# One register a tile, routing batch by batch, and 1/sqrt by Newton steps on VectorE

### Which function is being tuned?

```python
def _layernorm(x, axis=-1, eps=1e-05):
    m = jnp.mean(x, axis=axis, keepdims=True)
    v = jnp.var(x, axis=axis, keepdims=True)
    return (x - m) / jnp.sqrt(v + eps)

# _L0_attn_ref, for each sequence
    q, k = relu(q), relu(k)                      # 4 heads of 32
    v = concatenate([v, ones])
    vk = jnp.einsum('bhdn,bhne->bhde', v, k)
    out = jnp.einsum('bhde,bhen->bhdn', vk, q)
    out = out[:, :, :-1] / (out[:, :, -1:] + EPS)
    return out @ W_proj.T + b_proj

# _L0_ffn_ref
    scores = x @ gate_w.T
    mult1, mult2, idx = _sparse_mixer_top2(scores, JITTER_EPS)
    for e in range(E):
        w_tok = mult1 * (idx[:, 0] == e) + mult2 * (idx[:, 1] == e)
        h = jax.nn.silu(x @ w1[e].T) * (x @ w3[e].T)
        out = out + w_tok[:, None] * (h @ w2[e].T)

    x = x + 0.5 * _L0_ffn_ref(_layernorm(x), ...)
    x = x + _L0_attn_ref(_layernorm(x), ...)
    x = x + 0.5 * _L0_ffn_ref(_layernorm(x), ...)
```

### Which lines change?

- A region of the sorted buffer is now 4096 rows (a power of two) for each expert, so the expert is the first row shifted right by 12: SyncE reads one register a tile. The weights of the first four tiles are issued before the first wait for scattered rows.
- The second layer's routing takes one batch at a time (before: groups of 2, 1, 2, 1, 1, 1), with one more check of the tile tables; the batches' `START` steps and the second layer's `STEP0` are moved.
- The 1/sqrt of the normalisations inside the weave (16 of 24) leaves GpSimd for VectorE: a first guess by shift and integer arithmetic and three Newton steps, eleven operations on 128x2.
- At the start VectorE routes the first batch before it takes the statistics of the last three.

```diff
 BL = NB // NL
-GROUPS = ((1, 2, 2, 3), (2, 1, 2, 1, 1, 1))
+GROUPS = ((1, 2, 2, 3), (1,) * NB)
 TG = 3 * TPB
 TPE = T // P
 NS = (K * T + E * (P - 1)) // P
 ALWAYS = NS - 2
-REG = T + P
+REG_BITS = 12
+REG = 1 << REG_BITS
 SPARE = NS - K * T // P
-XROWS = E * REG + SPARE * P
+SPARE_AT = T + 2 * P
+XROWS = E * REG
+assert SPARE_AT + SPARE * P <= REG
 YROWS = K * T + (E + SPARE) * P
...
-CHECKS = tuple(tuple((m, full_after(m)) for m in ms) for ms in ((3, 4, 5), (3, 5, 6, 7)))
+CHECKS = tuple(tuple((m, full_after(m)) for m in ms) for ms in ((3, 4, 5), (3, 4, 5, 6, 7)))
 EARLY = tuple(c[-1][1] for c in CHECKS)
...
-STEP0 = (4, 45)
-START = (56, 59, 62, 66, 72, 80, 88, 97)
+STEP0 = (4, 44)
+START = (54, 57, 60, 63, 74, 82, 90, 98)
 WOVEN = GROUPS[0][-1]
...
             def spare_pads():
                 sp.wait_ge(consts_ready, 3)
                 for f in range(2):
-                    sp.dma_start(sorted_rows[f][E * REG:XROWS, :].rearrange("(n p) r -> p n r", p=P),
+                    sp.dma_start(sorted_rows[f][SPARE_AT:SPARE_AT + SPARE * P, :].rearrange("(n p) r -> p n r", p=P),
                                  pad_rows[:, E:E + SPARE, :]).then_inc(pads_written, 16)
-            def load_tile(f, c):
-                s = c % RING
+            rows_at = {}
+            def load_weights(f, c):
                 first_of = (0,) + tuple(n for _, n in CHECKS[f])
                 if c in first_of:
                     sp.wait_ge(tables_ready[f], first_of.index(c) + 1)
                 w = c % WR
-                e = nc.sync.value_load(tile_tab[0:1, f, 0, c:c + 1], min_val=0, max_val=E - 1)
-                at = nc.sync.value_load(tile_tab[0:1, f, 1, c:c + 1], min_val=0, max_val=XROWS - P)
+                rows_at[f, c] = nc.sync.value_load(tile_tab[0:1, f, 1, c:c + 1], min_val=0, max_val=XROWS - P)
                 if c >= WR:
                     sp.wait_ge(up_ps_ready[f], c - WR + 1)
                 if f == 0 and c == 0:
                     sp.wait_ge(w13_all_loaded, 32)
-                sp.dma_start(w13[f][:, w:w + 1, :, :], w13_all[:, bass.ds(e, 1), :, :]).then_inc(w13_loaded[f][w], 16)
+                sp.dma_start(w13[f][:, w:w + 1, :, :], w13_all[:, bass.ds((rows_at[f, c] >> REG_BITS).with_bounds(min_val=0, max_val=E - 1), 1), :, :])\
+                    .then_inc(w13_loaded[f][w], 16)
+            def load_rows(f, c):
+                s = c % RING
                 if c == 0:
                     for b in range(CHECKS[f][0][0]):
                         sp.wait_ge(rows_scattered[f][b], 16 * K * TPB)
...
                     sp.wait_ge(y_scattered[f][s], 16 * (c // RING))
-                sp.dma_start(xg[f][:, s, :], sorted_rows[f][bass.ds(at, P), :]).then_inc(xg_loaded[f][s], 16)
+                sp.dma_start(xg[f][:, s, :], sorted_rows[f][bass.ds(rows_at[f, c], P), :]).then_inc(xg_loaded[f][s], 16)
+            def load_tile(f, c):
+                load_weights(f, c)
+                load_rows(f, c)
             def all_scattered(f):
...
                 sp.dma_start(out[:, TPB * b:TPB * (b + 1), :], X[:, TPB * b:TPB * (b + 1), :]).then_inc(out_stored, 16)
             def step(f, c, half):
-                if half == 0 and 0 <= c + AHEAD < ALWAYS:
+                if half == 0 and c == -AHEAD:
+                    for i in range(AHEAD):
+                        load_weights(f, i)
+                if half == 0 and 0 <= c + AHEAD < AHEAD:
+                    load_rows(f, c + AHEAD)
+                if half == 0 and AHEAD <= c + AHEAD < ALWAYS:
                     load_tile(f, c + AHEAD)
                 if c == ALWAYS - AHEAD and half == 1:
                     alone(sp, f, lambda i: load_tile(f, i))
...
                     in_=y[f][:, s, :], in_offset=None).then_inc(y_scattered[f][s], 16)
-            def batch_rstd(b):
-                pool.wait_ge(var_ready, NL + b + 1)
-                rstd_of(slice(TPB * b, TPB * (b + 1)), var_eps, rstd, rstd_ready)
-            def batch_rstd2(b):
-                pool.wait_ge(var2_ready, b + 1)
-                rstd_of(slice(TPB * b, TPB * (b + 1)), var_eps2, rstd2, rstd2_ready)
             def x_and_bias(b):
...
                   (scatter_group(3), 20), (scatter_group(2), 19), (scatter_group(1), 18), (scatter_group(0), 17),
-                  (batch_rstd, 9), (x_and_bias, 2), (batch_rstd2, 1))
+                  (x_and_bias, 2))
         @block.scalar
...
                 stats_of(span(b), stats2, mv2, var_eps2, var2_ready)
+            def newton(s, ve, r, ready):
+                v.tensor_scalar(guess[:].bitcast(I32), ve[:, s].bitcast(I32), 1, None, ALU.logical_shift_right)\
+                    .then_inc(dve_own, 1)
+                dve.wait_ge(dve_own, own.next())
+                v.tensor_scalar(r[:, s].bitcast(I32), guess[:].bitcast(I32), -1, 0x5f3759df, ALU.mult, ALU.add)\
+                    .then_inc(dve_own, 1)
+                for i in range(3):
+                    dve.wait_ge(dve_own, own.next())
+                    v.tensor_tensor(guess[:], r[:, s], r[:, s], ALU.mult).then_inc(dve_own, 1)
+                    dve.wait_ge(dve_own, own.next())
+                    v.scalar_tensor_tensor(correction[:], guess[:], -0.5, ve[:, s], ALU.mult, ALU.mult).then_inc(dve_own, 1)
+                    dve.wait_ge(dve_own, own.next())
+                    v.scalar_tensor_tensor(r[:, s], correction[:], 1.5, r[:, s], ALU.add, ALU.mult)\
+                        .then_inc(ready if i == 2 else dve_own, 1)
+            def x2_rstd(b):
+                dve.wait_ge(var2_ready, b + 1)
+                newton(span(b), var_eps2, rstd2, rstd2_ready)
+            def x3_rstd(b):
+                dve.wait_ge(var_ready, NL + b + 1)
+                newton(span(b), var_eps, rstd, rstd_ready)
             def x2_shift(b):
...
                 dve.wait_ge(rstd_ready, n + 1)
                 shift_of(slice(TL * n, TL * (n + 1)), mv, rstd, shift, shift_ready)
-            for n in range(NL):
+            load_stats(0)
+            for n in range(1, 5):
                 load_stats(n)
-                if n:
-                    load_shift(n - 1)
-            load_shift(NL - 1)
+                load_shift(n - 1)
             route_top(0, 0)
             route_choose(0, 0)
+            load_shift(4)
             route_count(0, 0)
             place_rows(0, 0)
             place_sums(0, 0)
             slot_rows(0, 0)
+            for n in range(5, NL):
+                load_stats(n)
+                if n > 5:
+                    load_shift(n - 1)
+            load_shift(NL - 1)
             for b in (2, 4):
                 route_top(b, 0)
                 route_choose(b, 0)
...
                   (route_choose, 14), (route_count, 14), (route_top, 13),
-                  (x3_shift, 10), (x3_stats, 9), (x3, 8), (att_den, 6), (att_div, 6), (kv_mask, 5),
-                  (x2_shift, 2), (x2_stats, 1), (y_sum, 0), (x_and_experts, 0))
+                  (x3_shift, 10), (x3_stats, 9), (x3_rstd, 9), (x3, 8), (att_den, 6), (att_div, 6), (kv_mask, 5),
+                  (x2_shift, 2), (x2_stats, 1), (x2_rstd, 1), (y_sum, 0), (x_and_experts, 0))
             for b in range(len(OUT_STEP), NB):
```

More of the change, by code:

```diff
@@ L157, in build @@
         shift = sb("shift", [P, NT])
+        guess = sb("guess", [P, TPB])
+        correction = sb("correction", [P, TPB])
         stats2 = sb("stats2", [P, NT, 6])
@@ L528, in _ @@
                        allow_small_or_imprecise_dtypes=True)
-            g.iota(spare_row[:], [[P, NS]], base=E * REG - (NS - SPARE) * P, channel_multiplier=0,
+            g.iota(spare_row[:], [[P, NS]], base=SPARE_AT - (NS - SPARE) * P, channel_multiplier=0,
                    allow_small_or_imprecise_dtypes=True).then_inc(consts_ready, 1)
@@ L703, in write_pad @@
                     act.wait_ge(consts_ready, 3)
-                first = nc.scalar.value_load(pad_tab[0:1, f, e:e + 1], min_val=0, max_val=E * REG - P)
+                first = nc.scalar.value_load(pad_tab[0:1, f, e:e + 1], min_val=0, max_val=XROWS - P)
                 nc.scalar.dma_start(sorted_rows[f][bass.ds(first, P), :], pad_rows[:, e, :]).then_inc(pads_written, 16)
```

### What does the profiler show before the change?

How to read it: one execution, slowest core, us unless ns; L and a number is a source line. 1 busy time by engine, 2 the same in 40 slices (tenths; PEclk the granted TensorE clock), 3 DMA queues, 4 the chain that set the end, 5 groups by cost and what they waited for, 6 DMA issues and landing times.

```text
span 347.2 us, 7853 instructions
## 1 busy us (share of the span) xinstructions
PE 276.1 (80%) x2250; PEld 259.6 (75%) x2250; DVE 151.1 (44%) x675; ACT 137.4 (40%) x370; POOL 160.8 (46%) x200
## 2 busy tenths in 40 slices
PE   1761897998989969978891477999999999997930
PEld 1550797898989969978781366898999999997930
DVE  7887333122222164546863356474554222221351
ACT  5740332343434435654540324445353444443410
POOL 6577677542323333442377405765646333332330
PEclk9999999999999999999998569999999999999995
DMA  6992699865665677633013433266667666656763
GB/s 168 394 405 94 237 222 295 274 226 182 224 228 203 216 236 233 212 106 114 9 47 116 158 107 129 80 207 219 219 211 261 233 209 229 223 182 213 240 200 107
DMA packets 43449, 68.27 MB, mean 197 GB/s; under 512 B 5616, under 2 KB 29552, under 8 KB 43280
## 3 DMA queue, kind: packets, MB, share of 16 engines
q1 hardware_dynamic: 36688, 57.58, 48.8%
q0 software_dynamic: 4416, 9.12, 8.0%
q10 hardware_dynamic: 2304, 1.07, 1.1%
HBM read 16.79 MB, written 12.15 MB: 83 GB/s over the span
## 4 chain that ended last, share of the span: by engine, by line
PE 30%; SPq 26%; issue 14%; POOL 11%; DVE 9%; DMA 5%; ACT 4%; ACTq 0%; POOLq 0%; DVEq 0%
PE bank L1231 15%; SPq L397 9%; POOL sorted_rows L488 7%; PE bank L1241 6%; SPq L417 6%; SPq L403 5%; SPq L398 5%; DMA xg<-sorted_rows 2%; POOL rstd L481 2%; PE bank L1282 2%; DMA Y<-results 2%; POOL results L495 2%; ACT xrow L592 1%; PE bank L1297 1%; DVE stats L724 1%
## 5 line engine op out<-in xcount | busy, mean ns | idle before, releaser
L1231 PE MATMUL bank<-xT,w 128*128 128x128 f32 x1184 | 151.1, 282 | 2.9 <-DVE hT L933 1.7
L1231 PEld LDWEIGHTS bank<-xT,w 128*128 128x128 f32 x1184 | 143.2, 197 | 5.1 <-DVE hT L933 2.4
L495 POOL DMA_INDIRECT results<-y,xg x74 | 72.2, 976 | 102.4 <-ACT y L648 96.3
L933 DVE TENSOR_TENSOR hT<-bank,silu 128x512 f32<-128x512 f32 x74 | 51.0, 689 | 114.0 <-PE bank L1231 107.2
L1241 PE MATMUL bank<-w_sb,hT 128*128 x592 | 79.8, 278 | 1.1 <-ACT y L648 1.1
L488 POOL DMA_INDIRECT sorted_rows<-xrow,slot x64 | 62.1, 971 | 37.5 <-DVE slot L835 17.9
L1241 PEld LDWEIGHTS bank<-w_sb,hT 128*128 128x128 f32 x592 | 72.1, 192 | 2.8 <-issue 1.5
L579 ACT ACTIVATE silu<-bank 128x512 f32<-128x512 f32 x74 | 44.1, 596 | 38.7 <-PE bank L1231 38.0
L648 ACT ACTIVATE y<-bank,xg 128x128 f32<-128x128 f32 x74 | 27.1, 367 | 40.6 <-PE bank L1241 37.8
L579 ACT ACTIVATE xT<-bank 128x128 f32<-128x128 f32 x74 | 20.5, 277 | 53.2 <-PE bank L1213 52.2
L481 POOL TENSOR_TENSOR rstd<-var_eps,minus_half 128x2 f32<-128x2 f32 x24 | 17.0, 710 | 32.3 <-DVE var_eps L731 31.9
(11 more groups left out here) (134 smaller groups left out, 226.7 us busy)
## 6 DMA issues: line engine op xcount, KB each, us to landing
w<-w_all SPq DMA_DIRECT2D x74, 512.0 KB, 3.5
xg<-sorted_rows SPq DMA_DIRECT2D x74, 65.0 KB, 2.8
w_all<-w_in SPq DMA_DIRECT2D x2, 2048.0 KB, 11.5
Y<-results SPq DMA_DIRECT2D x16, 256.0 KB, 3.6
w_sb<-w_in SPq DMA_DIRECT2D x1, 2048.0 KB
results<-y,xg POOLq DMA_INDIRECT x74, 3.1
sorted_rows<-pad_rows ACTq DMA_DIRECT2D x16, 65.0 KB
X<-x_in SPq DMA_DIRECT2D x8, 128.0 KB, 2.8
```

The costliest lines, as they stand in the source:

```text
L495: g.indirect_dma_start(out=results[f], out_offset=bass.IndirectOffsetOnAxis(ap=xg[f][:, s, C:C + 1].bitcast(I32), axis=0), in_=y[f][:, s, ...
L933: v.tensor_tensor(hT[:, c % PR, :], up_ps[:], silu[:, c % PR, :], ALU.mult).then_inc(hT_ready[f], 1)
L1231: last = mm(ps[:, cols], w13[f][:, c % WR, i, cols], xT[:, c % PR, :], start=True, stop=True)
```

### How long did it take before?

| | before |
|---|---|
| median of 3 runs | 352.22 us (348.52 to 353.44) |
| profiled execution | 349.09 us, span 347.2 us |
| TensorE matmul busy | 276.1 us (80%) |
| VectorE busy | 151.1 us (44%) |
| ScalarE busy | 137.4 us (40%) |
| GpSimd busy | 160.8 us (46%) |
| TensorE matmul busy, 75 to 117 us | 39.69 of 42 us |
| TensorE matmul busy, 160 to 195 us | 19.96 of 35 us |
| TensorE matmul busy, 236 to 290 us | 52.65 of 54 us |
| chain that ended last | PE 30%, SyncE's queue 26%, issue 14%, GpSimd 11%, VectorE 9% |

### What was predicted before the run?

SyncE's queue was taken to pace the first expert stage, then TensorE, with a hole between stages where batch steps follow one another; 352.2 minus 6, 2 and 5 gives 339 us, range 329 to 349.

### Did it help?

The kernel now needs 4.5% more time.

The changed kernel took 367.57 us (median of 4 runs, 364.3 to 369.26) against 351.83 us before: 1.045 times as long, 95% interval 1.034 to 1.056. The profiled execution spans 367.5 us where the one before spanned 347.2 us. The kernel before was timed again beside each experiment and took 349.5 to 351.8 us by the median, so a difference between two runs that were timed at different times is sure to about 2 us only. A ratio is one of means and leaves out runs over 1.5% slower than the fastest of their kernel, so it can differ a little from the quotient of two medians.

The account below looks back on a forecast made before the run.

Parts of the forecast that it names:

- SyncE's part: Expert stages: one register a tile makes TensorE the pace, 6 us gained in the first stage, 2 us in the second.
- The start, taken as unchanged: Before the first tile: no change, since GpSimd's twelve scatters still set it and its last start-up 1/sqrt waits for later statistics.
- The middle, taken as 5 us faster net: Between the expert stages, 160 to 195 us: Newton on VectorE, batch-by-batch routing and earlier attention shorten TensorE's hole, 5 us net.
- The gain behind scatters: Between the stages: the 1/sqrt's wait behind GpSimd's scatters, nearly 5 us, goes away on the few batches where it paces.
- The strongest way to a slower kernel: VectorE's order: sixteen Newton chains each hold product and TensorE 1.2 us, 19 us, less SyncE's 8, 363 us; slower 0.06.

### Why was the prediction wrong?

The forecast was 339 us, 329 to 349, against 367.57 measured. The main cause of the slower time is the Newton chains on VectorE, which cost about 30 us: with the sixteen 1/sqrt back on GpSimd, and everything else of the change kept, the kernel took 335.63 us, and the chains put alone into the kernel before took it from 349.81 to 375.46 us. The kernel before took 349.5 to 351.8 us by the median at different times, so differences of medians below are sure to about 2 us.

- **SyncE's part, 6 us in the first stage and 2 us in the second: right, and a little low.** With one register a tile (and the start order) alone the kernel took 339.71 us against 350.97. A tile fell from 3.01 to 2.79 us, the pace of TensorE. From tile 0 to tile 24 this gave 7.9 us, about half of it in the first five tiles, and from tile 51 to tile 73 3.3.
- **The start, taken as unchanged: 3 us off.** The forecast left it alone because GpSimd's scatters set it and only the last start-up 1/sqrt wait longer. But those 1/sqrt stand ahead of the scatters in GpSimd's order: the last three wait until 15.09 us for statistics that VectorE now takes behind the first routing, the first scatter starts at 19.39 us in place of 16.09, and the first expert product at 43.1 in place of 39.9. By tile 5 the faster pace has made up for it.
- **The middle, taken as 5 us faster net: this step failed.** It granted the chains 32 us of VectorE's time, rightly sized (32.9 us in the trace), and then let nearly all of it vanish off the path, against a gain of up to 5 us where a batch's 1/sqrt stood behind scatters. In truth the chains cost about as much as they are long: taking two of three Newton steps out, 96 operations, brought 367.57 to 347.44 us, about 0.2 us for each, as much as one of them and the gap behind it take. VectorE was busy only 44% of the span before, but each chain is a string of dependent operations between a batch's statistics and its normalised rows, and in VectorE's fixed order it also stands ahead of the next expert product. ScalarE and TensorE, in their own fixed orders, wait behind it: in one such step TensorE waited 6.5 us for normalised rows, in place of 1.0 with GpSimd doing the 1/sqrt.
- **What the forecast missed: two chains in one step.** With batches eight steps apart, one batch's 1/sqrt for the second expert layer meets the next batch's for attention. VectorE then takes 7.4 us from the first statistics to the shifts, and 8.64 us pass from one expert product to the next; with GpSimd doing the 1/sqrt beside VectorE's statistics the same step takes 3.83 us. Moving the last three batches to nine steps apart, so that the chains never meet, brought 367.57 to 355.38 us; what the spacing alone would bring was not run. The meetings are not the whole loss: 11.6 us of it lie between tiles 24 and 36, where no two chains share a step.
- **The clock, which the forecast left out.** Between tiles 24 and 51 TensorE is busy 134.79 us for 978 matmuls at a mean granted clock of 0.84; with the 1/sqrt on GpSimd it is 125.53 us for the same number at 0.91. Of the 31.7 us between those two stretches, 177.4 and 145.7, about 9 us are thus slower matmuls, and the rest is idle time of TensorE. Behind the wait of 6.5 us the granted clock was 0.50, and sixteen matmuls took 3.41 us in place of 1.79. The 0.2 us an operation above holds such a part too: with two Newton steps out, 5.5 of the 19.4 us between tiles 24 and 51 are faster matmuls.
- **The gain behind scatters was mostly another part's.** VectorE waited 11.6 us for GpSimd's 1/sqrt before. It waits as long, 11.6 us, with one register a tile alone, but 4.6 us when routing goes batch by batch and the 1/sqrt stays on GpSimd. Most of what Newton was to remove was gone without it. In the order of before the gain was real but small: with the chains put in alone, the long gap between tiles 36 and 37 fell from 30.3 to 27.4 us. With routing batch by batch it is 20.5 us with GpSimd doing the 1/sqrt and 23.8 with the chains.
- **Routing batch by batch with the moved steps** is worth about 4 us while GpSimd does the 1/sqrt (339.71 to 335.63), and costs 7 to 9 us with Newton on VectorE (358.50 to 367.57). That it costs there because the moved steps let the chains meet three times, where those of before let them meet twice, is argued from the step numbers and not shown.

The strongest way to a slower kernel that the forecast named, Newton chains holding the expert products for 19 us and a time of 363 us, is the mechanism that the runs showed, with the chance of a slower kernel given as 0.06. That 363 lies so near 367.57 is in part luck: the chains cost about 30 us and not 19, and the rest of the change gave 14 us and not 8.

### What carries over to other kernels?

A share of busy time says nothing of a chain of small dependent operations in a fixed order. Count its whole length as added, for every batch where a wait ends on it, unless the trace shows slack there. Before an operation is moved off an engine that works beside the busy one, read whether it really stood in a queue there; and work out which stages of neighbouring batches land in the same step, since their chains then add up. When several changes come as one, time each without the others: here about 14 us of gain lay hidden under a loss of about 30.

### What did the hardware show beyond that?

GpSimd's 1/sqrt is one power operation on 128x2 and takes 0.70 us, as its group with the 1/sqrt back on GpSimd shows (count, busy us, mean ns, idle before):

```profile
L501 POOL TENSOR_TENSOR rstd<-var_eps,minus_half 128x2 f32<-128x2 f32 x24 | 16.9, 704 | 27.5 <-DVE var_eps L751 27.0
```

A Newton chain's eleven operations keep VectorE busy for 2.06 us (32.9 us for sixteen chains), three times as long. Some Newton operations took far longer than 0.18 us. VectorE's chain of waits after shows two of them:

```profile
221.70 0.80 DVE correction L973
222.52 0.63 DVE rstd L975
```

GpSimd's timeline after, at that time:

```profile
221.39 0.96 POOL L508 DMA_INDIRECT sorted_rows<-xrow,slot  x1 [0.30 <-issue]
222.38 0.73 POOL L525 TENSOR_TENSOR XB<-X,bproj_sb 128x256 f32<-128x256 f32 x1
```

All eight Newton operations above 0.4 us in that trace come in such pairs around this addition of GpSimd's, the first starting ahead of it; together they take 3.8 us more than 0.18 us each would. With the last three batches nine steps apart only one chain still runs beside the addition, and only its pair is slow (0.61 and 0.62 us). The Trainium skill, "GPSIMD Engine Reference", "1. Specifications", says that GpSimd shares its SBUF interfaces with VectorE, with contention for VectorE's instructions in a 2-port perf mode or with two SBUF inputs. The eight slow ones all have two inputs, which fits; but with one Newton step a chain, an operation of one input took 0.67 us beside the same addition, and no run shows in which mode it ran. No run took the addition away either, so the cause stays open.
